# Starting the expert tiles before the routing is finished

## The chip, the cores and the metric

The kernel runs on one NeuronCore of a Trainium2 chip. The metric is the device time of one execution in microseconds; a median of several runs is given where there are several.

## The reference

The input is 16 batches of 512 tokens of width 128, in float32. Two sublayers follow each other, each with a layernorm ahead of it, a layernorm behind it and a residual added:

```
x = x + layernorm(attention(layernorm(x)))     # 16 heads of 8, softplus on q and k,
                                               # linear: cumulative sums of k*v and k
x = x + layernorm(ffn(layernorm(x)))           # 8 experts, each token takes its top 2
    logits = x @ gate_w.T ; probs = softmax(logits) ; the two largest
    h = gelu(x @ w1[e].T + b1[e])  (128 -> 512) ; y = h @ w2[e].T + b2[e]  (512 -> 128)
    out = sum over the two choices of y * prob
```

## The kernel before, in words

**Attention stage.** `run_steps` goes through 22 steps. A step handles several batches at once, each at another phase; `OFFSETS` gives the lag of each phase: E (layernorm, lag 0), F (q, k, v and softplus, 1), M (cumulative products, 2), O (output transposed and projected, 3), W (variance for the layernorm, 4), Q (residual, 4), R (routing, 5) and S (scatter, 6). So batch 15 has its products in step 17, and steps 18 to 21 hold only the ends of the pipeline: projection of batch 15, residuals of 14 and 15, routing of 13 to 15, scatters of 12 to 15. Within a step the order on each engine is written out by hand, and engines meet at semaphores only.

**Routing (phase R).** ScalarE writes the normalised rows of a batch (L503), TensorE transposes them (L665), ScalarE copies them (L508), TensorE computes the logits (L682). VectorE takes the largest eight and their indices (L905 to L916), makes a one-hot form (L918 to L924), TensorE counts ranks with triangular products (L714 to L718), and VectorE adds them to the running count `base` of each expert and so gets the slot of each token and choice (L943 to L953). GpSimd then scatters the rows to a bucket per expert in HBM, in eight indirect DMAs a batch, one of 128 rows each (L1148). The tiles `rows`, `slot` and `x1` have two buffers, by the parity of the batch.

**Table.** When all slots are known, VectorE works out how many tiles of 256 rows each expert has, and for each of the 71 tiles its expert `ex_i` and its first row `row_i` (17 operations, L998 to L1016). SyncE stores pad rows behind the end of each bucket (L340), waits for pads, table and all scatters (L342 to L345), and loads rows.

**Expert stage.** `run_tiles` goes through 71 tiles: four written out, a loop, three written out. TensorE in tile i does `rows_T(i)` (two transposes), `up(i-1)` (twelve products of 256 columns) and `down(i-2)` (eight products). ScalarE copies the transposed rows into a high part (L550) and then runs the four Gelus of tile i-1 (L561). VectorE in tile i copies the expert's weights (L1031, L1035), works out the destinations (L1040, L1044), subtracts the low part (L1047) and then adds the bias to the output of tile i-2 (`finish`, L1055). GpSimd sends the output rows to their places with two indirect DMAs a tile (`send`, L1179). Four buffers (`RING`) hold rows, outputs and destinations; L1043 waits until the sends of tile i-4 have landed. The transposed rows have two PSUM banks, as have the outputs (L204).

**End.** For each batch the two chosen outputs are loaded, weighted with the probabilities, normalised and added to the residual. The probabilities (L1020 to L1024) come ahead of the tiles; their exponential is L544.

Of the kernel before, what the change touches and what calls it, by code (L numbers as in the profile page):

```python
# [50 lines left out]
STEPS = B + 6  # L51
TABLE_OPS = 17
# [13 lines left out]
def build(nc, x, params, w1, wexp, pad, out):  # L66
# [6 lines left out]
    with ExitStack() as ctx:  # L73
# [85 lines left out]
        ge, gen = (t[:, 0:MOE_TILES * E].rearrange("p (i e) -> p i e", e=E) for t in (f_exp, f_ln))  # L159
        cmp32 = f_abs[:, 0:E * 32].rearrange("p (e b) -> p e b", e=E)  # L160
# [38 lines left out]
        y0_ps, y2_ps, half_ps = (small[:, D + HV + k * 2 * NT:D + HV + (k + 1) * 2 * NT] for k in range(3))  # L199
        rden = kv_ps[1][:, 0:NT * H].rearrange("p (c h) -> p c h", c=NT)  # L200
        inter_ps = small[:, D:D + HV]
# [35 lines left out]
        table, pads_in = sem("table"), sem("pads_in")  # L237
# [47 lines left out]

        def run_tiles(eng, tile):


            for i in range(RING):
                tile(i, i, 0)  # L290
            with eng.Fori(1, MOE_TILES // RING) as t:
                for q in range(RING):
                    tile(RING * t + q, q, t)
            for i in range(MOE_TILES // RING * RING, MOE_TILES):
                tile(i, i % RING, i // RING)

# [6 lines left out]
        def _(sp):  # L303
# [11 lines left out]
            def step(at):  # L315
# [6 lines left out]
                if "Q" in at:  # L322
                    j, p, r = at["Q"]
                    first = tile_of(sp, j)
                    if isinstance(j, int) and j == 0:
                        sp.wait_ge(w1_lo, 2)
                    wait(sp, x1_done, j * NT + NT)
                    sp.dma_start(x1_all[:, bass.ds(first, NT), :], x1[p][:]).then_inc(x1_kept[p], 16)
                if "O" in at:
                    j, p, r = at["O"]  # L330
                    first = tile_of(sp, j)
                    wait(sp, x1_done, (j - 1) * NT)
                    sp.dma_start(xr[p][:], x_v[:, bass.ds(first, NT), :]).then_inc(xr_in[p], 16)

            run_steps(sp, step)

            sp.wait_ge(table, 1)
            for e in range(E):
# [3 lines left out]
            sp.wait_ge(pads_in, 16 * (E + 1))  # L342
            sp.wait_ge(table, TABLE_OPS)
            for p in range(2):
                sp.wait_ge(scattered[p], (B // 2) * 2 * NT * 16)  # L345
# [8 lines left out]
            run_tiles(sp, load_rows)  # L354
# [74 lines left out]
        def _(act):  # L429
# [18 lines left out]

            def step(at):
# [12 lines left out]
                if W_ and not (isinstance(W_[0], int) and W_[0] >= B):  # L462

                    act.wait_ge(a_mm, W_[0] + 1)
                    for c in range(NT):
                        act.activation(squares[:, c, :], out_ps[:, c * D:(c + 1) * D], ACT.Square, scale=D ** -0.5,
                                       accum_out=mv["a"][:, c, 1:2]).then_inc(stat["a"], 1)
# [32 lines left out]
                if R:  # L500
                    j, p, r = R
                    wait(act, scattered[p], r * 2 * NT * 16)
                    normalise("ar", NT, lambda c: rows[p][:, c, 0:D], lambda c: x1[p][:, c, :], rows_done)  # L503
                    act.activation(rows[p][:, :, D], token[:, bass.ds(tile_of(act, j), NT)], ACT.Copy
                                   ).then_inc(token_done, 1)
                    act.wait_ge(x2T_mm, j + 1)
                    wait(act, logit_mm, j)
                    act.activation(xn2T[:], out_ps[:], ACT.Copy).then_inc(x2T_sb, 1)  # L508
# [10 lines left out]
                if O:  # L519
                    j, p, r = O  # L520
                    act.wait_ge(oT_mm, j + 1)
                    wait(act, a_mm, j)
                    act.activation(oT[:], out_ps[:], ACT.Copy).then_inc(oT_sb, 1)
# [5 lines left out]
                if R:  # L529
                    j, p, r = R  # L530
                    act.wait_ge(route, j * 10 + 5)
                    act.activation(top_all[:, bass.ds(tile_of(act, j), NT), :], top[:], ACT.Copy
                                   ).then_inc(top_kept, 1)
# [9 lines left out]
            act.wait_ge(below_top, 1)  # L543
            act.activation(etop_all, etop_all, ACT.Exp).then_inc(exp_done, 1)  # L544
            act.preload_act_table(ACT.Gelu_apprx_tanh)
            def tile(i, q, r):
# [3 lines left out]
                act.activation(xgT_hi[p][:], gT_ps[p][:, 0:T], ACT.Copy).then_inc(gT_sb, 1)  # L550
# [13 lines left out]
            run_tiles(act, tile)  # L564
# [3 lines left out]
            act.preload_act_table_set("natural_log_exp_and_others")  # L568

# [33 lines left out]
        def _(pe):  # L603
# [37 lines left out]

            def step(at):
# [16 lines left out]
                if R:  # L659
                    j, p, r = R  # L660
                    pe.wait_ge(rows_done, j * NT + NT)

# [569 lines left out]
```

## Time and profile before

| | |
|---|---|
| median of 3 runs | 742.73 us (740.22 to 744.10) |
| the profiled execution | 738.57 us, span 736.5 us |
| granted TensorE clock, mean | 0.902 |
| TensorE busy (products) | 563.4 us, 76% |
| VectorE busy | 535.6 us, 73% |
| ScalarE busy | 442.7 us, 60% |
| GpSimd busy | 448.0 us, 61% |
| DMA queues of SyncE / of GpSimd | 41.60 MB / 17.06 MB |

The shares are means over stages of different kinds: attention to about 372 us, then routing's end, scatters and table to about 423 us, the expert tiles to about 671 us, and the end. Engines in rows are named PE (TensorE; PEld its weight loads), DVE (VectorE), ACT (ScalarE), POOL (GpSimd) and SPq (SyncE's queue). An issued DMA's row on POOL shows how long the engine took to issue it, not how long the data moved. Text in square brackets is the idle time before the row and what ended it.

### The profile page before, as it was taken

The numbers are of one execution on the slowest core, as the hardware profiler recorded it, in microseconds if no ns is written. First come the engines' busy times: TensorE is split into PE (matmuls) and PEld (weight loads), VectorE is DVE, ScalarE is ACT, GpSimd is POOL, SyncE is SP. The second block draws the span as 40 slices with busy tenths as digits, with TensorE's granted clock in tenths as the row PEclk, the third lists the DMA queues.
The fourth block names the chain that finished last, engine by engine and source line by source line (L and its number), as shares of the span: only waits on it lengthen the run. The fifth ranks groups of instructions, "written<-read, shape, count | busy, mean of one in ns | idle before, by whom it ended". The sixth has DMA issues, their size and how long they took to land.

```text
span 736.5 us, 16200 instructions
## 1 busy us (share of the span) xinstructions
PE 563.4 (76%) x3734; PEld 447.4 (61%) x3735; DVE 535.6 (73%) x1794; ACT 442.7 (60%) x1373; POOL 448.0 (61%) x354
## 2 busy tenths in 40 slices
PE   2488888888888888888753099999999999994000
PEld 1255555555555555555443099999999999994000
DVE  2698999989899999899953555555565555552898
ACT  4786668777578777665232155555555555552775
POOL 0455556878878888788856536666666666664000
PEclk9699999999999999999965589999999999998555
DMA  9100111112222112211221322222222222212774
GB/s 349 35 16 0 44 44 54 52 41 74 71 63 65 42 48 72 72 51 52 65 67 62 111 74 83 70 76 83 65 72 77 65 78 81 72 57 76 239 240 147
DMA packets 53025, 59.02 MB, mean 80 GB/s; under 512 B 7388, under 2 KB 42337, under 8 KB 52736
## 3 DMA queue, kind: packets, MB, share of 16 engines
q1 hardware_dynamic: 44352, 41.60, 18.5%
q0 software_dynamic: 8640, 17.06, 7.2%
q8 instruction: 11, 0.18, 0.1%
q14 instruction: 22, 0.18, 0.1%
HBM read 31.98 MB, written 23.37 MB: 75 GB/s over the span
## 4 chain that ended last, share of the span: by engine, by line
PE 35%; DVE 8%; issue 3%; ACT 2%; DMA 2%; POOL 2%; DVEq 1%; SPq 0%; POOLq 0%; ACTq 0%
PE small L756 8%; PE out_ps L756 8%; PE kv_ps L744 2%; PE kv_ps L745 2%; PE kv_ps L746 2%; PE qk_ps L744 2%; PE qk_ps L745 2%; PE qk_ps L746 2%; POOL bucket L1148 1%; DVE rows L1103 1%; PE st_ps L733 1%; PE xv_ps L733 1%; PE st_ps L682 1%; DVE xn L1077 1%; DVE f_relu L1084 1%
## 5 line engine op out<-in xcount | busy, mean ns | idle before, releaser
L1179 POOL DMA_INDIRECT ychoice<-f_abs,dest x142 | 158.1, 1113 | 98.5 <-issue 72.7
L1137 POOL TENSOR_TENSOR kv<-qk,vx 128x1024 f32<-128x1024 f32 x64 | 127.1, 1988 | 58.5 <-PE kv_ps L633 42.6
L1148 POOL DMA_INDIRECT bucket<-rows,slot x128 | 125.6, 982 | 42.4 <-issue 41.6
L633 PE MATMUL kv_ps<-kv,par 128*128 128x512 f32 x256 | 125.9, 615 | 1.6 <-DVE o L937 1.6
L861 DVE TENSOR_REDUCE num<-prod 128x144 f32<-128x1152 f32 (+1 forms) x64 | 93.2, 1456 | 0.5
L826 DVE TENSOR_TENSOR prod<-kv_ps,qk 128x512 f32<-128x512 f32 x128 | 83.6, 681 | 10.8 <-PE kv_ps L633 10.5
L756 PE MATMUL out_ps<-W,f_exp 128*128 x576 | 70.0, 274 | 0.0
L756 PE MATMUL small<-W,f_ln 128*128 x560 | 68.1, 274 | 0.0
L756 PEld LDWEIGHTS out_ps<-W,f_exp 128*128 128x128 f32 x576 | 67.3, 191 | 0.0
L633 PEld LDWEIGHTS kv_ps<-kv,par 128*128 128x128 f32 x256 | 45.7, 197 | 34.5 <-issue 34.5
L756 PEld LDWEIGHTS small<-W,f_ln 128*128 128x128 f32 x560 | 65.5, 191 | 0.0
L561 ACT ACTIVATE f_exp<-kv_ps,prod 128x256 f32<-128x256 f32 x144 | 56.6, 474 | 12.5 <-PE kv_ps L746 12.5
L561 ACT ACTIVATE f_ln<-qk_ps,prod 128x256 f32<-128x256 f32 x140 | 54.9, 475 | 10.4 <-PE qk_ps L746 10.4
L1160 POOL TENSOR_TENSOR qkT<-f_ln,f_relu 128x1024 f32<-128x1024 f32 x16 | 37.7, 2356 | 27.8 <-ACT f_ln L485 25.9
L1035 DVE CAST we<-w_parts 128x1024 fp32r x71 | 50.5, 711 | 1.8 <-PE kv_ps L746 0.8
L550 ACT ACTIVATE xgT_hi<-xv_ps 128x256 fp32r<-128x256 f32 x36 | 13.9, 385 | 57.4 <-PE xv_ps L733 57.4
L1031 DVE COPY prod<-W 128x134 f32 x71 | 16.5, 233 | 43.2 <-DVE f_abs L1055 41.4
L744 PE MATMUL kv_ps<-xgT_lo,we 128*128 128x256 f32 x144 | 44.3, 308 | 0.4 <-DVE xgT_lo L1047 0.4
L744 PE MATMUL qk_ps<-xgT_lo,we 128*128 128x256 f32 x140 | 42.7, 305 | 0.0
L626 PE MATMUL small<-state,qkT 128*128 128x144 f32 x96 | 23.8, 331 | 23.1 <-DVE state L851 23.1
L649 PE MATMUL qk_ps<-xnT,par 128*128 128x512 f32 x64 | 35.2, 676 | 8.2 <-ACT xnT L538 8.2
L745 PE MATMUL kv_ps<-xgT_hi,we 128*128 128x256 f32 x144 | 41.3, 287 | 0.0
(186 smaller groups left out, 1426.8 us busy)
## 6 DMA issues: line engine op xcount, KB each, us to landing
xe<-bucket SPq DMA_DIRECT2D x36, 132.0 KB
xn<-bucket SPq DMA_DIRECT2D x35, 132.0 KB, 2.2
xe<-in_x SPq DMA_DIRECT2D x16, 256.0 KB, 3.7
xr<-in_x SPq DMA_DIRECT2D x16, 256.0 KB, 3.3
x_all<-x SPq DMA_DIRECT2D x16, 256.0 KB, 2.5
qkT<-ychoice SPq DMA_DIRECT2D x16, 256.0 KB, 2.9
out<-rows SPq DMA_DIRECT2D x16, 256.0 KB, 2.4
W<-in_wexp SPq DMA_DIRECT2D x1, 2584.0 KB, 10.9
```

What stands on the lines that cost most here:

```text
L561: act.activation(hid[p][:, f, :], h_ps(p, f), ACT.Gelu_apprx_tanh, bias=we[q][:, B1_AT + f:B1_AT + f + 1]).then_inc(h_done, 1)
L633: pe.matmul(kv_ps[k][:], tri_s, kv[c % 2][:, k * 512:(k + 1) * 512], start=True, stop=True).then_inc(cum, 1)
L744: pe.matmul(h_ps(p, f), w_hi, xgT_lo[p][:], start=True, stop=False)
L745: pe.matmul(h_ps(p, f), w_lo, xgT_hi[p][:], start=False, stop=False)
L756: m = pe.matmul(y_ps[p][:, k * D:(k + 1) * D], hid[p][:, f, k * P:(k + 1) * P], w2, start=(f == 0), stop=(f == FC - 1))
L826: v.tensor_tensor(prod[c % 2][:, hs, 0:DH, 0:DH], kv_ps[k][:].rearrange("p (h e d) -> p h e d", h=8, d=DH), qk[p][:, c, 0:D].rearrange("p ...
L861: v.tensor_reduce(num[:, c], prod[c % 2][:, :, :, 0:parts], AX, ALU.add).then_inc(m_red, 1)
L1035: v.tensor_copy(we1[q % 2][:], w1_parts[:, bass.ds(e, 1), :, :].rearrange("p a k f -> p (a k f)")).then_inc(we_done, 1)
L1137: gp.tensor_tensor(kv[c % 2][:].rearrange("p (h e d) -> p h e d", h=H, d=DH), qk[p][:, c, D:2 * D].rearrange("p (h d) -> p h d", h=H)[:, : ...
L1148: gp.indirect_dma_start(out=bucket, out_offset=bass.IndirectOffsetOnAxis(ap=slot[p][:, n:n + 1], axis=0), in_=rows[p][:, n // 2, :], in_of ...
L1160: gp.tensor_tensor(qkT[p][:], f_ln[:], f_relu[:], ALU.add).then_inc(soft_sum, 1)
L1179: gp.indirect_dma_start(out=ychoice, out_offset=bass.IndirectOffsetOnAxis(ap=dest[q][:, k:k + 1], axis=0), in_=yv[q][:, k, :], in_offset=N ...
```

## The change

The loop now has 18 steps. `first_tiles` builds, from the counts of batches 0 to 11 (kept in `cnt_early` after step 16), a table of the first 40 tiles, taking of each expert only tiles that these counts fill; 12288 rows make at least 40 such tiles. The tile loop starts with it, and its first 28 tiles are written out. Beside them each engine gets pieces of what steps 18 to 21 did, by dictionaries from tile number to piece. Batch 12 is scattered ahead of the first send; batches 13 to 15 are scattered one indirect DMA a tile, in tiles 3 to 26. A second table of 19 operations for tiles 40 to 70 stands on VectorE in tiles 22 to 24, the pad stores on SyncE in tiles 28 to 35, and a wait for second table, pads and all scatters before row load 40. The transposed rows and the outputs have one PSUM bank each, as the other banks serve the remaining pieces; the waits of `rows_T` and `down` change with it. Gelu and the layernorm's logarithm need different function tables on ScalarE, so the pieces `guess_late` switch there and back. The exponential and the probabilities move behind the last tile.

```diff
-STEPS = B + 6
-TABLE_OPS = 17
+STEPS = B + 2
+EARLY = B - 4
+FULL = 40
+OPEN = 28
+FIRST_OPS, REST_OPS = 14, 19
...
-        gT_ps, y_ps = (xv_ps, st_ps), (out_ps, small)
+        gT_ps, y_ps = xv_ps, small
...
+        def run_tiles(eng, tile, beside, count, rest=None):
+            for i in range(count):
+                tile(i, i % RING, i // RING)
+                if i in beside:
+                    beside[i]()
+            for first, end in ((count, FULL), (FULL, MOE_TILES)):
+                if first == FULL and rest:
+                    rest()
+                if first < end:
+                    with eng.Fori(first // RING, end // RING) as t:
+                        for q in range(RING):
+                            tile(RING * t + q, q, t)
...
SyncE
+            sp.wait_ge(first_table, FIRST_OPS)
+            sp.wait_ge(xnT_mm, B)
             for p in range(2):
-                sp.wait_ge(scattered[p], (B // 2) * 2 * NT * 16)
+                sp.wait_ge(scattered[p], (EARLY // 2) * 2 * NT * 16)
...
+            beside = {3: lambda: keep_x1(late(B - 2)), 12: lambda: keep_x1(late(B - 1))}
+            for e in range(E):
+                beside[OPEN + e] = lambda e=e: pad_rows_of(e)
...
ScalarE
+            def guess_late(j):
+                act.preload_act_table_set("natural_log_exp_and_others")
+                guess(act, "ar", j)
+                act.preload_act_table(ACT.Gelu_apprx_tanh)
+            beside = {1: lambda: rows_copy(late(B - 3)), 2: lambda: attention_copy(late(B - 1)), 3: squares_and_top,
+                      4: lambda: guess_late(B - 1), 7: lambda: rows_late(B - 2), 9: lambda: rows_copy(late(B - 2)),
+                      10: lambda: guess_late(B), 11: lambda: keep_top(late(B - 2)), 15: lambda: rows_late(B - 1),
+                      17: lambda: rows_copy(late(B - 1)), 19: lambda: keep_top(late(B - 1))}
...
TensorE
-                wait(pe, gT_lo, i - 1)
+                wait(pe, gT_lo, i)
...
-                wait(pe, y_done, i - 1)
+                wait(pe, y_done, i)
...
+            beside = {0: lambda: rows_transposed(late(B - 3)), 1: logits_and_attention, 2: lambda: projection(late(B - 1)),
+                      4: lambda: ranks(late(B - 3)), 8: lambda: rows_transposed(late(B - 2)),
+                      9: lambda: logits_of(late(B - 2)), 12: lambda: ranks(late(B - 2)),
+                      16: lambda: rows_transposed(late(B - 1)), 17: lambda: logits_of(late(B - 1)),
+                      20: lambda: ranks(late(B - 1))}
...
VectorE
+            first_tiles()
+            refine(B - 2, apart_late)
+            residual(late(B - 2))
...
+            beside = {0: lambda: x1_sums(B - 2), 2: lambda: largest_of(B - 3), 3: lambda: choices(late(B - 3)),
+                      5: lambda: slots_of(late(B - 3)), 6: lambda: refine(B - 1, apart_late),
+                      7: lambda: residual(late(B - 1)), 8: lambda: x1_sums(B - 1), 10: lambda: largest_of(B - 2),
+                      11: lambda: choices(late(B - 2)), 13: lambda: slots_of(late(B - 2)),
+                      14: lambda: refine(B, apart_late), 18: lambda: largest_of(B - 1),
+                      19: lambda: choices(late(B - 1)), 21: lambda: slots_of(late(B - 1)), 22: rest_counts,
+                      23: rest_experts, 24: rest_rows, 25: logits_below_top}
+            run_tiles(v, tile, beside, OPEN)
...
+            probabilities()
...
GpSimd
+            send_rows(B - 4, range(2 * NT))
...
+            beside = {}
+            for n in range(2 * NT):
+                for k in range(3):
+                    beside[3 + 2 * NT * k + n] = lambda j=B - 3 + k, n=n: send_rows(j, (n,))
+            run_tiles(gp, send, beside, OPEN)
```

The pieces named there (`rows_of`, `rows_copy`, `squares_of`, `keep_top`, `attention_copy`, `rows_transposed`, `logits_of`, `ranks`, `attention_transposed`, `projection`, `refine`, `residual`, `largest`, `indices`, `choices`, `slots_of`) are the old instructions of the phases put into functions. `send_rows(j, choices)` waits for batch j's slots, indices, token numbers and rows and issues the scatters of the given choices.

## Rows read from the trace of the kernel before

**Rows 1.** Busy time by stretch: from:to, length, busy us (instructions), granted clock, DMA.

```profile
180.00:230.00 50.00, 43.28 (x218) 27.05 (x216) 44.06 (x150) 37.09 (x117) 39.94 (x29) 0.97 0.18 55
...
372.00:423.00 51.00, 14.56 (x92) 11.80 (x92) 23.36 (x129) 12.28 (x36) 31.81 (x32) 0.52 0.25 83
...
500.00:560.00 60.00, 60.00 (x525) 60.00 (x524) 34.71 (x103) 33.68 (x87) 39.12 (x35) 1.00 0.26 75
```

**Rows 2.** Timeline, last step to first tile: start, us, engine, line, names, idle before.

```profile
372.41 0.22 DVE L953 TENSOR_REDUCE slot<-psel 128x8 int32<-128x64 f32 x1
...
373.50 1.13 DVE L885 SCALAR_TENSOR_TENSOR x<-out_ps,nw_ar,xr 128x128 f32<-128x128 f32 x4
...
374.66 0.87 DVE L398 BATCH_NORM_STATS2 st_r<-x 128x6 f32<-128x128 f32 x4
...
421.02 1.47 SPq L351 DMA_DIRECT2D xe<-bucket  x2
...
423.13 0.66 PE L733 MATMUL xv_ps<-par,xe 128*128 128x128 f32 x2 [18.38 <-DMA xe<-bucket]
```

**Rows 3.** Chain of waits around the first tiles: start, us, what.

```profile
417.91 2.30 DMA bucket<-rows,slot
...
431.59 0.22 PE st_ps L733 x2
```

**Rows 4.** Timeline of the table, the pads and the table switch.

```profile
406.56 0.43 DVE L1000 TENSOR_TENSOR f_abs<-cnt,par 128x256 f32<-128x256 f32 x1
...
406.85 1.28 ACT L545 ACT_TABLE_LOAD   x1
...
407.30 8.88 SPq L340 DMA_DIRECT2D bucket<-pad_rows  x8
...
407.99 0.75 DVE L1005 TENSOR_TENSOR f_exp<-par,tend 128x568 f32<-128x568 f32 x1
...
412.68 0.27 DVE L1016 CAST ex_i<-ex_min 128x71 int32<-128x71 f32 x1
```

**Rows 5.** Timeline, TensorE's pieces that move, in one step and in the hole.

```profile
342.15 0.63 PE L665 MATMUL out_ps<-par,rows 128*128 128x128 f32 x4
...
344.01 1.03 PE L682 MATMUL st_ps<-par,xn2T 128*128 128x8 f32 x8 [0.35 <-DVE state L851]
...
348.30 1.16 PE L699 MATMUL out_ps<-w_oc,oT 128*128 128x128 f32 x8
...
349.29 0.19 PE L714 MATMUL st_ps<-hot_b,tri_b 128*128 128x8 bf16 x2
...
376.93 1.87 PE L682 MATMUL st_ps<-par,xn2T 128*128 128x8 f32 x8 [0.69 <-ACT xn2T L508]
```

**Rows 6.** Timeline, VectorE's routing of batch 15.

```profile
402.27 0.19 DVE L905 COPY logit<-st_ps 128x32 f32<-128x32 f32 x1 [6.41 <-PE st_ps L682]
...
403.71 0.23 DVE L918 TENSOR_TENSOR hot<-par,topi 128x64 f32<-128x64 f32 x1
...
404.79 0.19 DVE L943 TENSOR_TENSOR pos<-st_ps,base 128x32 f32<-128x32 f32 x1 [0.63 <-PE st_ps L718]
```

**Rows 7.** Timeline, one tile of the expert stage.

```profile
500.23 0.38 PE L733 MATMUL st_ps<-par,xn 128*128 128x128 f32 x2
...
502.53 0.42 DVE L1047 TENSOR_TENSOR xgT_lo<-st_ps,xgT_hi 128x256 fp32r<-128x256 f32 x1
...
503.67 0.38 PE L733 MATMUL xv_ps<-par,xe 128*128 128x128 f32 x2
```

**Rows 8.** GpSimd's transfers: grouped; min/median/max ns of one; one in the timeline.

```profile
L1179 POOL DMA_INDIRECT ychoice<-f_abs,dest x128 | 143.7, 1122 | 77.6 <-issue 66.8 <-DVE dest L1044 9.1 <-DVE f_abs L1055 1.7
...
L1179 POOL DMA_INDIRECT ychoice<-f_abs,dest x142: 982/984/1501, 432.9 to 674.5; - x142
...
L1148 POOL DMA_INDIRECT bucket<-rows,slot x32: 953/959/1445, 373.4 to 417.9; - x32
...
368.05 0.95 POOL L1148 DMA_INDIRECT bucket<-rows,slot  x1 [0.30 <-issue]
```

More of the change, by code:

```diff
@@ L284, in run_steps, with late @@
                 step(stages(i, i // 2, i % 2))
[L286 to L293, printed above, removed]
+                if i in between:
+                    between[i]()
+        def run_tiles(eng, tile, beside, count, rest=None):
[10 more added lines that the diff above has]
+                            tile(RING * t + q, q, t)
             for i in range(MOE_TILES // RING * RING, MOE_TILES):
                 tile(i, i % RING, i // RING)
+        def late(j):
+            return j, j % 2, j // 2
         def h_ps(p, f):
@@ L461, in step @@
                     act.activation(e_shift[:], e_sum[:], ACT.Copy, scale=-1 / D).then_inc(stat["e"], 1)
[L462 to L467, printed above, removed]
+                if W_:
+                    squares_of(W_)
                 if F:
@@ L500, in step @@
                 if R:
[L501 to L508, printed above, removed]
+                    rows_of(R)
+                    rows_copy(R)
                 if F:
@@ L659, in step @@
                 if R:
-                    j, p, r = R
-                    pe.wait_ge(rows_done, j * NT + NT)
-                    wait(pe, x1_done, (min(j + 2, B) if isinstance(j, int) else j + 2) * NT)
-                    for c in range(NT):
-                        m = pe.transpose(out_ps[:, c * P:(c + 1) * P], rows[p][:, c, 0:D], idn)
-                    m.then_inc(x2T_mm, 1)
+                    rows_transposed(R)
                 if F:
@@ L862, in summed, with refine, residual @@
                                 AX, ALU.add).then_inc(m_red, 1)
+            def refine(j, where=apart):
+                newton_apart("ar", j, mv["ar"][:, :, 1], mv["ar"][:, :, 0], -1.0, 1, 2 * NT, where)
+            def residual(at):
+                j, p, r = at
+                hold(v, (newton["ar"], j * 6 + 6), (xr_in[p], r * 16 + 16), (x1_kept[p], r * 16),
+                     (rows_done, (j - 1) * NT))
+                for c in range(NT):
+                    v.scalar_tensor_tensor(x1[p][:, c, :], out_ps[:, c * D:(c + 1) * D], nw["ar"][:, 4, c:c + 1],
+                                           xr[p][:, c, :], ALU.mult, ALU.add).then_inc(x1_done, 1)
@@ new lines, in largest, with indices @@
+            def largest(at):
+                j, p, r = at
+                v.wait_ge(logit_mm, j + 1)
+                v.tensor_copy(logit[:], logit_ps).then_inc(route, 1)
+                hold(v, (route, j * 10 + 1), (top_kept, j))
+                for c in range(NT):
+                    v.max(top[:, c, :], logit[:, c, :]).then_inc(route, 1)
+            def indices(at):
+                j, p, r = at
+                hold(v, (route, j * 10 + 5))
+                for c in range(NT):
+                    m = v.max_index(topi[:, c, :], top[:, c, :], logit[:, c, :])
+                    m.then_inc(route if c < NT - 1 else meta, 1)
@@ L880, in step @@
                 if Q:
[L881 to L886 removed]
+                    residual(Q)
                 k1_product(at, 2)
@@ L1028, in tile, with x1_sums, largest_of @@
+            def x1_sums(j):
+                v.wait_ge(x1_done, j * NT + NT)
+                for c in range(NT):
+                    tile_sums(v, "r", c, x1[j % 2][:, c, :])
+                means(v, "r", j)
+            def largest_of(j):
+                largest(late(j))
+                indices(late(j))
+            v.wait_ge(w1_lo, 2)
+            first_tiles()
+            refine(B - 2, apart_late)
+            residual(late(B - 2))
             def tile(i, q, r):
@@ L1173, in _, with send_rows @@
             run_steps(gp, step)
+            def send_rows(j, choices):
+                at = late(j)
+                gp.wait_ge(slots, j * 4 + 4)
+                gp.wait_ge(meta, j * 2 + 2)
+                gp.wait_ge(token_done, j + 1)
+                gp.wait_ge(rows_done, j * NT + NT)
+                scatter(at, choices)
+            send_rows(B - 4, range(2 * NT))
             def send(i, q, r):
```

388 lines of the change are left out of this document (236 added, 152 removed).

## The prediction

> **What bounds the kernel now.** I read three views in this order. First the busy time by stage [rows 1]: from 372 to 423 us TensorE is busy 14.6 of 51 us, at a granted clock of 0.52; deep in the expert stage, 500 to 560 us, it is busy throughout (60.0 of 60) at 1.00, and every other engine has idle time (GpSimd, the fullest, is busy 39.1). So there is a hole between the attention stage and the expert stage, and the expert stage is bound by TensorE alone. Then the timeline over the hole [rows 2]: VectorE ends the last attention step (batch 12's slots) at 372.63, and the first expert tile is transposed at 423.13. The 50.5 us between are the routing of batches 13 to 15, the table, and the scatters. Last, the chain of waits [rows 3]: what ends the hole isn't the table, done at 412.95 [rows 4], but GpSimd's last scatter (issued 417.91, landed 2.30 us later). In the expert stage one tile takes 3.44 us: the transposes that begin a tile start at 500.23 and at 503.67 [rows 7], and TensorE has no empty moment between.
>
> **The change, part by part.**
>
> *The hole.* After the change the loop ends at 372.63 as now, and the first table follows at once. Its fourteen operations (one is the count, taken a step earlier): the compare and its sum 0.46 each with the gap (0.43 by [rows 4]), two of 64 elements some 0.25 each, a minimum 0.2, four over 320 elements instead of 568, read between 0.43 (256 elements) and 0.75 (568), so 0.53 each, and four narrow ones at 0.2 to 0.27. Sum 4.6 us: table at 377.2. Now 2.9 us pass from the landed scatter (420.2) to the first transpose (423.13) [rows 2, 3]; the same chain of register load, row load and landing puts the first transpose at 377.2 + 2.9 = 380.1. The scatters of batches 0 to 11, which the load waits for, are out by then (the last is issued at 368.05 [rows 8] and lands 2.3 us later). The start moves 43.0 us forward. Bounds: 41 to 45.
>
> *The head, tiles 0 to 2.* TensorE here also transposes batch 13's rows and batch 15's attention output, and computes logits and the projection. At the half clock that the hole leaves, [rows 5] give 1.87 for logits (1.03 at full clock), some 1.1 for each four transposes (0.63), and the projection is 1.16 plus two bias products of some 0.4, to twice that. That is 6 to 7 us. The logits in tile 1 wait for ScalarE's copy, which stands in its queue behind the first tile's four Gelus: an estimate of 2 us in which TensorE has nothing. ScalarE and VectorE also put the batch 13 normalisation and refine plus residual (372.63 to 374.63 now, 2.0 [rows 2]) ahead of tile 0; that lies beside the first row loads. I take 8.5 (bounds 5 to 12), so tile 3 starts 34.5 us earlier than its 431.59 now [rows 3].
>
> *Tiles 3 to 26, TensorE's and VectorE's side.* TensorE gets transposes twice (0.5 to 0.63), logits twice (1.03) and ranks three times (0.5) [rows 5]: 4.7 us with nothing beside it. VectorE: in a tile it ends the low part at 502.95; the next transposes, which wait for it after the change, start at 503.67, with their weights 0.1 earlier [rows 7]. An insertion stands ahead of a low part, so it costs what it has over some 0.6 us, unless TensorE is itself kept in that tile. By [rows 2, 6] the pieces are: largest and indices 1.4 (402.27 to 403.71), choices 0.45, slots 0.8, refine 0.85, residual 1.13, sums 1.25. Where TensorE has no piece of its own beside them the excess is 0.85 twice and 0.2 five times. The second table stands in tiles 22 to 24 in pieces of 2.5, 1.85 and 1.5 us (worked out as above): 4.1 over. Together 6.9 us. TensorE and VectorE alone thus make these 24 tiles 11.6 us longer, 3.92 a tile.
>
> *Tiles 3 to 26, GpSimd's side.* This is the part that I let decide. GpSimd sends two outputs a tile, mean 1.122 us of one, and stood idle 0.6 before one on average (77.6 us before 128); between two that follow at once it is 0.30 [rows 8]; now one scatter a tile comes between them, at least 0.96 and 0.30 again. Undisturbed: 2 x 0.98 + 0.96 + 3 x 0.30 = 3.82 us. But sends take 0.98 to 1.44, and 1.122 on average, in the tile loop, and the scatters that ran beside the table reached 1.445 where the median is 0.959 [rows 8]. In today's tile this lengthening is 2 x 0.14 = 0.28 with GpSimd sending two thirds of the time; sending four fifths of it, 0.35. So 4.17 us a tile against TensorE's 3.44: 24 x 0.73 = 17.5 us. The output ring has four buffers, and VectorE's destination of tile i waits until tile i-4 is sent; by [rows 7] and the 2.3 us of landing the slack in it is about 1.2 us. What remains is 16.3 us, more than the 11.6 of the other two engines, which then fall into GpSimd's time and don't add. Bounds: 9.1 (3.82 a tile; then the 11.6 decides) and 28 (the two added).
>
> The Trainium skill ("GPSIMD Engine Reference", section 1, Specifications) says that GpSimd's SBUF interfaces are shared with VectorE, with contention from VectorE instructions in a 2-port mode or with two SBUF inputs. The 0.98 and 1.44 of [rows 8] agree with it; without that rule the tile would cost 3.82 and the excess would be set by the other two engines.
>
> *Single PSUM banks.* The transposes now wait for the previous tile's low part and the down product for the previous tile's copy. Both come before they are needed in an undisturbed tile: the low part by 0.6 us [rows 7], the copy during the next up product. Cost 0, at most 0.2 a disturbed tile, inside the bounds above.
>
> *ScalarE's table switches.* Two pairs of 1.28 us [rows 4] with two small activations, 3.2 us each time. The cover is ScalarE's idle time; they delay the high part by 2 us where some 1.4 are free. 0 while GpSimd is the bound, else 0.6 each.
>
> *Pads.* Eight pad stores cost SyncE 8.88 us in all now [rows 4], and come in tiles 28 to 35, one per tile of 3.44 us, while row loads run tiles ahead. 0; bounds 0 to 2.
>
> *The end.* The exponential and the probabilities move behind the last tile, 0.7 on ScalarE and 1.6 on VectorE. They lie beside the last sends and first output loads, some 8 us. 0. If that cover were gone it would be 2.3.
>
> **Sum.** 43.0 - 8.5 - 16.3 = 18.2 us less. Against the profiled execution: 738.57 (span 736.5) less 18.2 is 720.4. The median of the runs, 742.73, lies 4.2 above that execution; I take the difference off the median: **724.5 us**.
>
> **Rivals.**
>
> A. *The scatters hide.* GpSimd keeps its 3.82 or less a tile, or its backlog is soaked up, and only TensorE and VectorE count. For: 3.82 is below 3.92; GpSimd is idle 0.6 before a send now. Against: of these 0.6 at least 0.30 stays, and the long sends are there. Gain 34.5 - 9 = 25.5 to 23, less if the table's pieces bite: 718. With the head at its low end: 714.
>
> B. *The ring makes it serial.* Each late send holds VectorE's destination, that holds the low part and the transposes, and the insertions add to it rather than fall into it. For: the path from a destination to its send spans four tiles with little slack. Against: worked through, it is some 14 of the 16.7 us that four GpSimd-bound tiles take. Gain 34.5 - 16.3 - 11.6 = 6.6: 736.
>
> C. *Slower: the half clock.* TensorE starts tile 0 after a hole, and then stalls in every tile. If the clock stays at its lower level (1.2 GHz) a tile costs near 6.7 instead of 3.44 us; what is gained is eaten when it stays so for more than about ten tiles, and over all of tiles 3 to 26 the kernel takes 742.7 - 34.5 + 78 = 786. Against: from 180 to 230 us TensorE was busy 43.3 of 50 and the clock was 0.97 [rows 1], and 3.44 of 4.17 is no less busy.
> The Trainium skill ("TensorE: Matmul & The Clock Gate", Part 1) puts it so: "the default state is throttled, and activity releases the throttle"; the 0.52 of the hole and the 1.00 of the expert stage agree [rows 1].
>
> D. *It doesn't start early*: some wait in the new order (a semaphore reached only by an insertion later in another queue) holds the first tiles until routing is over. I followed each inserted wait to a piece at least as early in its engine's order and found none. 740.
>
> **Chances.** Forecast 0.50; A 0.27; B 0.15; C 0.05; D 0.03. The range reaches from A's low end to B: 713 to 736. What this kernel's measurement can tell from no change is about 0.5%, 3.7 us. Faster: forecast, A and nearly all of B, 0.91; same: the rest of B and D, 0.04; slower: C, 0.05.
>
> **What would show it.** First transpose near 380; tile 3's near 397; between there and tile 27 a mean of about 4.1 us a tile, GpSimd with idle pieces of 0.30 only and VectorE's destination waiting for the sends' landing; from tile 28 on 3.44 again; clock 0.9 or more after the head. If VectorE's destination never waits and GpSimd shows longer idle pieces, A is right. If tiles take over 4.5 us, B. I am wrong altogether if the clock is at 0.5 beyond 400 us, or if the first transpose comes after 390.

## The result, and the profile after

The changed kernel takes **723.26 us** (median of 4 runs, 721.39 to 725.59) against 743.41 (740.22 to 744.29) of the kernel before: a ratio of 0.974, 95% interval 0.970 to 0.978. The forecast was 724.5.

The profiled execution took 725.59 us, span 723.5. Busy time by stretch, with the columns of [rows 1]:

```profile
372.00:384.00 12.00, 0.77 (x18) 0.70 (x18) 10.58 (x33) 4.68 (x16) 7.16 (x7) 0.70 0.19 53
384.00:398.00 14.00, 12.39 (x76) 11.33 (x77) 6.61 (x35) 5.38 (x13) 2.80 (x4) 0.77 0.31 92
...
415.80:513.70 97.90, 88.77 (x772) 86.27 (x772) 58.83 (x221) 53.13 (x136) 75.95 (x73) 1.00 0.33 96
560.00:620.00 60.00, 59.27 (x510) 58.38 (x509) 35.75 (x103) 33.24 (x85) 37.31 (x35) 1.00 0.24 67
```

The hole of [rows 1], 51 us with TensorE busy for 14.6, has shrunk to some 8 us between the last slots and the first transposes. In its place stands a stretch of 98 us in which TensorE is busy for 91% of the time at the full clock. GpSimd, issuing for 76 of the 98 us, is what bounds it. Late tiles (560 to 620) show TensorE 0.7 us short of the 60.00 of before.

The timeline from the end of the loop to the third tile:

```profile
374.61 0.69 DVE L1065 TENSOR_TENSOR o<-num,kv_ps 128x512 f32<-128x512 f32 x1
...
375.76 0.22 DVE L1011 TENSOR_REDUCE slot<-psel 128x8 int32<-128x64 f32 x1
375.90 0.42 DVE L1117 TENSOR_TENSOR kv<-cnt_early,par 128x256 f32<-128x256 f32 x1
...
380.33 0.18 DVE L1142 CAST ex_i<-ex_of 128x40 int32<-128x40 f32 x1
...
383.87 0.66 PE L820 MATMUL xv_ps<-par,xe 128*128 128x128 f32 x2 [11.23 <-DMA xe<-bucket]
...
389.49 1.06 PE L728 MATMUL st_ps<-par,xn2T 128*128 128x8 f32 x8 [1.44 <-ACT xn2T L503]
...
397.61 0.38 PE L820 MATMUL xv_ps<-par,xn 128*128 128x128 f32 x2
```

The table runs from 375.90 to 380.51, 4.6 us. The first transpose follows 3.4 us later, 7.9 us after the last slots of the loop, where [rows 2] have 50.5. In the head TensorE stands empty for 1.44 us at the logits, for ScalarE's copy.

GpSimd's timeline, inside its full stretch and at its end:

```profile
440.02 0.99 POOL L1375 DMA_INDIRECT ychoice<-f_abs,dest  x1 [0.30 <-issue]
441.32 0.99 POOL L1375 DMA_INDIRECT ychoice<-f_abs,dest  x1 [0.30 <-issue]
442.61 1.11 POOL L1334 DMA_INDIRECT bucket<-rows,slot  x1 [0.30 <-issue]
444.02 0.99 POOL L1375 DMA_INDIRECT ychoice<-f_abs,dest  x1 [0.30 <-issue]
...
507.26 1.19 POOL L1334 DMA_INDIRECT bucket<-rows,slot  x1 [0.30 <-issue]
...
512.76 0.98 POOL L1375 DMA_INDIRECT ychoice<-f_abs,dest  x1 [0.31 <-issue]
515.85 0.98 POOL L1375 DMA_INDIRECT ychoice<-f_abs,dest  x1 [2.10 <-issue]
```

From 415.76 to 513.74 every gap is 0.30 or 0.31, the price between two that follow at once [rows 8]. Send, send, scatter recur without a pause. The first idle piece (2.10) comes only after the last scatter, once the backlog is gone.

The list of waits, 397 to 520 us (engine, line, waited for: us in all, times, longest):

```profile
DVE dest L1222 <- DMA ychoice<-f_abs,dest: 19.9, 19, 3.0
PE xv_ps L820 <- DVE xgT_lo L1225: 10.2, 13, 2.1
```

And links of the chain of waits (start, us, what), the last of them at the longest hold, where the transposes of tile 32 come 5.73 us after those of tile 31:

```profile
473.46 2.27 DMA ychoice<-f_abs,dest
...
485.79 4.27 DMA ychoice<-f_abs,dest
...
497.93 3.54 DMA ychoice<-f_abs,dest
...
510.05 4.04 DMA ychoice<-f_abs,dest
...
514.18 0.10 DVE dest L1222
514.28 0.41 DVE xgT_lo L1225
514.69 0.04 issue
514.73 0.44 PE xv_ps L820 x2
```

This is the path that the forecast described: a send that lands late holds VectorE's destination four tiles on, that holds the low part behind it, and that the transposes. In the kernel before, VectorE's destination waited so twice, 1.2 us in all:

```profile
DVE dest L1044 <- DMA ychoice<-f_abs,dest: 1.2, 2, 0.7
```

The forecast took 2.3 us for a landing. The sends that were waited for landed 2.3 to 4.4 us after their issue began, the one of the longest hold after 4.04. In a second profile of the same kernel the same send (the second output of tile 27, for the destination of tile 31) landed after 2.4 us at the most:

```profile
506.51 0.99 POOL L1375 DMA_INDIRECT ychoice<-f_abs,dest  x1 [0.30 <-issue]
...
508.92 0.16 DVE L1222 TENSOR_TENSOR dest<-second,xn 128x2 int32<-128x2 f32 x1 [0.55 <-DMA ychoice<-f_abs,dest]
```

and there the transposes of tile 32 came 3.44 us after those of tile 31. This one hold is as large as the 2.3 us by which the two profiles differ in tiles 3 to 33 (table below). Landings of over 3 us also occur without the late scatters (3.3 us ahead of tile 28's destination and 3.6 ahead of tile 43's in the first kernel of the experiments). What makes a landing long is not shown.

**Where the time went**, from the two profiles. The starts of the tiles' transposes give each stretch; for tiles the excess over 3.44 us each is given. Before the loop's end all executions differ: VectorE's last product of the attention output (`o`) starts between 370.7 and 376.8 us over all runs, whatever the kernel. After has it at 374.61 (shown above), before at 371.26:

```profile
371.26 0.69 DVE L937 TENSOR_TENSOR o<-num,kv_ps 128x512 f32<-128x512 f32 x1
```

From it to the first transpose it is 51.9 us before, 9.26 after.

| | forecast | profile of after | a second profile of after |
|---|---|---|---|
| start moves forward, seen from the attention stage's end | 43.0 | 42.6 | 42.6 |
| head, tiles 0 to 2 | -8.5 | -5.4 | -5.6 |
| tiles 3 to 33 (the forecast's term was for tiles 3 to 26) | -16.3 | -17.5 | -15.2 |
| tiles 40 to 70 | 0 | -2.3 | -2.3 |
| end | 0 | -1.0 | -0.2 |
| attention stage ended later | | -3.3 | -0.2 |
| span shorter by | 18.2 | 13.0 | 19.1 |

The profiled execution of after is 2.3 us above its median, that of before 4.8 below the one measured with it; 13.0 and these make the 20.2 between the medians. In the forecast's own 24 tiles, from the transposes of tile 3 to those of tile 27, the excess is 14.1 us (a mean of 4.03 us a tile) and 13.6 in the second profile; the rest up to tile 33 is backlog.

### The profile page after: what moved, and what is told of

Its sections match the earlier page's. It is cut to its first block and busy times, and to the rows that moved or that the text cites. A ratio compares the mean times of both kernels' runs of the same rounds, so it can differ in the third digit from the quotient of the medians.

```text
span 723.5 us, 15830 instructions
## 1 busy us (share of the span) xinstructions
PE 563.7 (78%) x3734; PEld 445.8 (62%) x3735; DVE 537.9 (74%) x1812; ACT 446.5 (62%) x1377; POOL 444.6 (61%) x354
## 5 line engine op out<-in xcount | busy, mean ns | idle before, releaser
L1375 POOL DMA_INDIRECT ychoice<-f_abs,dest x142 | 152.3, 1072 | 89.5 <-issue 84.0
L1334 POOL DMA_INDIRECT bucket<-rows,slot x128 | 128.0, 1000 | 37.1 <-issue 32.9
L923 DVE TENSOR_TENSOR prod<-kv_ps,qk 128x512 f32<-128x512 f32 x128 | 83.7, 682 | 11.2 <-PE kv_ps L705 11.1
L612 ACT ACTIVATE xgT_hi<-xv_ps 128x256 fp32r<-128x256 f32 x71 | 27.3, 385 | 97.1 <-PE xv_ps L820 97.0
L843 PE MATMUL small<-W,f_exp 128*128 x576 | 70.1, 274 | 0.7 <-DVE f_abs L1233 0.7
L843 PEld LDWEIGHTS small<-W,f_exp 128*128 128x128 f32 x576 | 67.4, 191 | 0.9 <-issue 0.9
L1233 DVE TENSOR_TENSOR f_abs<-small,prod 128x256 f32<-128x256 f32 x71 | 30.0, 422 | 44.8 <-PE small L843 44.5
L623 ACT ACTIVATE f_ln<-qk_ps,prod 128x256 f32<-128x256 f32 x140 | 55.1, 474 | 11.3 <-PE qk_ps L833 11.2
L1213 DVE CAST we<-w_parts 128x1024 fp32r x71 | 52.1, 734 | 0.8 <-issue 0.2
```

The lines of the kernel that those rows point to most:

```text
L623: act.activation(hid[p][:, f, :], h_ps(p, f), ACT.Gelu_apprx_tanh, bias=we[q][:, B1_AT + f:B1_AT + f + 1]).then_inc(h_done, 1)
L843: m = pe.matmul(y_ps[:, k * D:(k + 1) * D], hid[p][:, f, k * P:(k + 1) * P], w2, start=(f == 0), stop=(f == FC - 1))
L923: v.tensor_tensor(prod[c % 2][:, hs, 0:DH, 0:DH], kv_ps[k][:].rearrange("p (h e d) -> p h e d", h=8, d=DH), qk[p][:, c, 0:D].rearrange("p ...
L1213: v.tensor_copy(we1[q % 2][:], w1_parts[:, bass.ds(e, 1), :, :].rearrange("p a k f -> p (a k f)")).then_inc(we_done, 1)
L1334: gp.indirect_dma_start(out=bucket, out_offset=bass.IndirectOffsetOnAxis(ap=slot[p][:, n:n + 1], axis=0), in_=rows[p][:, n // 2, :], in_of ...
L1375: gp.indirect_dma_start(out=ychoice, out_offset=bass.IndirectOffsetOnAxis(ap=dest[q][:, k:k + 1], axis=0), in_=yv[q][:, k, :], in_offset=N ...
```

## The experiments

The theory: in tiles 3 to 33 GpSimd's turns decide, at about 4.1 us a tile; the other engines' pieces fall into that time; and the ring of four output buffers is what carries GpSimd's lateness to TensorE. The rivals: A, TensorE's and VectorE's own pieces make the excess; B, the two add. Beside that there were a term sized wrongly (the head) and one not foreseen (tiles 40 to 70).

The runs were made in three groups, each on another chip with the kernel before measured beside it: 738.14 us with the first four, 739.08 with the next four, 739.46 with the last three, and 743.41 with the first result. So times of different groups are compared by their ratio to before, or by the stretches of the profiles.

**Without the 24 late scatters**

```
-            for n in range(2 * NT):
-                for k in range(3):
-                    beside[3 + 2 * NT * k + n] = lambda j=B - 3 + k, n=n: send_rows(j, (n,))
...
```

This kernel leaves out the rows of three batches, so its output is not the reference's. The rest of its edit keeps the second table and the waits in step with that and stores a filling once at the start.

> The changed kernel without the 24 scatters of batches 13 to 15 (their rows are left out of the buckets, the second table counts batches 0 to 12 only, and their outputs come from a filling stored at the start). All other pieces and all 71 tiles stay. Theory (GpSimd's serial issue time is what lengthens the tiles with a scatter beside them): from tile 3 to tile 33 the changed kernel took 120.7 us against 103.2 at 3.44 a tile; now only the pieces of TensorE and VectorE are left, 7 to 11 us, so 110 to 114 us and some 8 us less than the changed kernel: about 715 us. GpSimd then has idle pieces, and VectorE's destination waits for no landing. Rival (scatters hide, the pieces on TensorE and VectorE are the cost): tiles as long as in the changed kernel, 722 to 724 us.

716.42 us, ratio 0.967 (0.959 to 0.974). Tiles 3 to 33 are 11.2 us over 3.44 each, 6.3 less than in the first profile of after (17.5) and 4.0 less than in the second (15.2). The list of waits, 397 to 660 us:

```profile
PE xv_ps L829 <- DVE xgT_lo L1237: 7.0, 16, 1.5
...
DVE dest L1234 <- DMA ychoice<-f_abs,dest: 4.2, 7, 1.3
```

The destination's waits fall from 20.8 us (20 times, same stretch, in after) to 4.2. So the scatters do decide, as the theory has it. The pieces of TensorE and VectorE alone cost 11.2, where the forecast had worked out 11.6.

**Batches 13 to 15, two scatters a tile in twelve tiles**

```
+            for k, first in enumerate((5, 13, 21)):
+                for n in range(NT):
+                    beside[first + n] = lambda j=B - 3 + k, n=n: send_rows(j, (2 * n, 2 * n + 1))
```

> The same 24 scatters, but two a tile in twelve tiles (5 to 8, 13 to 16, 21 to 24) instead of one in each of 24. Theory: GpSimd's work is the same but the tiles in between, in which it has some 0.6 us to spare each, can be used only as far as the ring of four buffers lets GpSimd be late; bursts cost 2 us a tile: 2 to 5 us more than the changed kernel, 726 to 728 us. Rival (pieces on TensorE and VectorE are the cost): no change, 723.

727.92 us, ratio 0.983 (0.975 to 0.991). Tiles 3 to 33 are 22.4 us over, 5 to 7 more than in after. The destination's row of the waits, 397 to 660 us:

```profile
DVE dest L1222 <- DMA ychoice<-f_abs,dest: 23.8, 13, 3.1
```

Two scatters in a tile are worse than one in two: the ring hides a little lateness, not 2.5 us of it.

**The same scatters spread to tile 33, with pauses between**

```
-OPEN = 28
+OPEN = 36
+            places = ((3, 4, 5, 7, 8, 9, 11, 12), (13, 15, 16, 17, 19, 20, 21, 23), (24, 25, 27, 28, 29, 31, 32, 33))
```

> The same 24 scatters over tiles 3 to 33 instead of 3 to 26 (first 36 tiles written out). Theory: GpSimd has 0.6 to 0.9 us to spare in each tile without a scatter, so seven more such tiles inside the stretch give 3 to 5 us: 718 to 720 us. Rival: no change, 723.

719.56 us, ratio 0.973 (0.965 to 0.981), where after had 0.974. The time lies in the expected range, but by luck: tiles 3 to 40 are 18.8 us over against 17.5 and 15.2, so the gain that was expected there did not come. The destination still waits (397 to 660 us):

```profile
DVE dest L1222 <- DMA ychoice<-f_abs,dest: 16.4, 14, 2.7
```

So GpSimd's throughput does not seem to be the whole price. A reading that fits, and that no run takes apart: a scatter ahead of a send makes that one send late by some 1.3 us, and with four buffers there is little slack to take it, also where GpSimd has a pause a tile later. That would be rival B in part. What this kernel did gain is in tiles 40 to 70, 0.15 us over in place of 2.9, and that led to the runs on the loop's place.

**The kernel before, with the single PSUM banks alone**

```
-        gT_ps, y_ps = (xv_ps, st_ps), (out_ps, small)
+        gT_ps, y_ps = (xv_ps, xv_ps), (small, small)
```

> The kernel before with one PSUM bank for the transposed rows and one for the outputs, and the waits of the changed kernel, nothing else. Theory of the prediction (the banks cost nothing in an undisturbed tile): 742 to 744 us, tiles of 3.44 us. Rival (in the changed kernel's tiles from 40 on, one in four takes 3.78 us, because VectorE is late behind the loop's jump and the transposes now wait for it): 17 such tiles of 0.3 to 0.4 us, 5 to 6 us more, 748 to 750 us.

740.43 us, ratio 1.0005 (0.997 to 1.004), and all tiles from 3 to 40 at 3.44. The forecast's 0 holds for undisturbed tiles, and the banks alone make neither the excess nor the 2.9 us of tiles 40 to 70 (0.6 here, as in the kernel before). Whether they have a share in both where VectorE is late is not tested: only with one bank do the transposes wait for the low part of the tile just before, and VectorE is nowhere late enough in this kernel (0.87 us behind the jump, see below).

**The changed kernel once more**

> The changed kernel unaltered, on another chip than its first runs, as the measure for the other three. If the 3.4 us by which its attention stage ended later than before's in the first profiles are scatter between executions, this profile's first transpose comes anywhere from 380 to 384 us while the stretches between transposes repeat to 0.5 us: tiles 3 to 33 at 120.7, tiles 40 to 70 at 106.1. If they belong to the change, the first transpose is at 383.9 again. Ratio to before 0.97 to 0.98.

721.31 us, ratio 0.976 (0.968 to 0.984). The first transpose is at 380.77, so the later end of the attention stage was scatter between executions. Tiles 3 to 33 are 15.2 us over (17.5 in the first profile), where they were expected to repeat to 0.5 us, and tiles 40 to 70 2.9 again, to the hundredth. The first figure is known to some 2 us, the second is the kernel's.

**Forty tiles written out in place of 28**

```
-OPEN = 28
+OPEN = 40
```

> The changed kernel with its first 40 tiles written out instead of 28 (pads stay at tiles 28 to 35), so one loop fewer and another place of the last loop in the instruction stream. In the changed kernel one in four of the tiles from 40 on takes 3.78 us, 2.9 us in all; with 36 written out (the spread scatters) it was 0.15 in all, with one PSUM bank in the kernel before 0.6. Theory (where the loop lies decides how late VectorE's first copy behind the jump is): tiles 40 to 70 at 103.2 to 103.8, so some 2.5 us less than the changed kernel; tiles 3 to 33 as before at 120.7. Rival (it is the second table or the scatters that leave something behind): 106.1 again.

721.10 us, ratio 0.972 (0.965 to 0.979). Tiles 40 to 70 are 0.14 us over. In after, the first VectorE copy behind each jump of the loop, and the transposes that pay for it:

```profile
544.21 0.23 DVE L1209 COPY prod<-W 128x134 f32 x1 [1.21 <-issue]
...
545.68 0.42 DVE L1225 TENSOR_TENSOR xgT_lo<-xv_ps,xgT_hi 128x256 fp32r<-128x256 f32 x1
...
546.15 0.44 PE L820 MATMUL xv_ps<-par,xe 128*128 128x128 f32 x2 [0.17 <-DVE xgT_lo L1225]
```

and with 40 written out, tile 40 and tile 44 (behind the first jump):

```profile
545.16 0.23 DVE L1209 COPY prod<-W 128x134 f32 x1 [0.72 <-DVE f_abs L1233]
...
559.19 0.23 DVE L1209 COPY prod<-W 128x134 f32 x1 [0.99 <-DVE f_abs L1233]
```

1.08 to 1.21 us of idle time every fourth tile (seven times from tile 40 on) mostly makes that tile 3.78 us in place of 3.44; 0.95 to 0.99 costs nearly nothing, 0.87 in the kernel before nothing. The same loop body is slower behind 28 tiles and another loop than behind 40 tiles: not the second table, the pads or the scatters, which all stay, but what is written out ahead of it makes the difference. That it is the loop's place and not the number of loops is likely from the kernel with 36 written out, which still has two loops and 0.95 to 0.98. Why the place matters was not settled. The expected 2.5 us hardly show in the median (721.10 against 721.31 of after on the same chip); the four runs of this kernel lie between 717.95 and 723.85, and in the profiled one, the slowest, the head took 16.1 us against 13.7.

**Eight output buffers**

```
+OUTS = 8
-        yv = [f_abs[:, k * T:(k + 1) * T]... for k in range(RING)]
+        yv = [t[:, k * T:(k + 1) * T]... for t in (f_abs, qkT[0]) for k in range(RING)]
```

with `second`, `dest` and `y_sent` eight too, on top of the 40 tiles written out. The last loop then goes by eight tiles, which touches only tiles from 40 on.

> As the one with 40 tiles written out, and eight instead of four buffers for outputs and destinations (the last loop goes by eight tiles). Theory of the prediction (GpSimd is late only because it is full, and its lateness reaches TensorE only through the ring of four): GpSimd may now be four tiles later, so tiles 3 to 33 cost no more than without the scatters, 11.2 over 30 x 3.44 instead of 17.5, and GpSimd catches up in tiles 33 to 70, where it needs 3.0 to 3.2 of 3.44 us. 6 us less than the 40-tile kernel. VectorE's destination waits for no landing. Rival (scatters cost through something else: DMA traffic, contention on VectorE): 17.5 over again.

711.34 us, ratio 0.960 (0.954 to 0.967), 9.8 us less than with four on the same chip. Tiles 3 to 33 are 10.3 us over in place of 17.7 and tiles 33 to 40 0 in place of 0.6, so by the profiles some 8 of the 9.8 us are the ring's; the rest lies ahead of these tiles, where the two profiles also differ (the head took 14.1 against 16.1). Tiles 40 to 70 are 0.03 over. VectorE's destination waits for no landing at all. The stretch of GpSimd's full use:

```profile
415.80:513.70 97.90, 93.48 (x828) 92.22 (x827) 62.36 (x228) 55.95 (x142) 75.95 (x73) 1.00 0.34 100
```

GpSimd issues the same 73 transfers in the same 75.95 us as in after, and here goes on without a pause until 532 us. TensorE is busy for 93.5 of the 97.9 us in place of 88.8, with VectorE and ScalarE following it (62.4 and 56.0 in place of 58.8 and 53.1): it gets through more tiles in the same time. The work of no engine has changed over the kernel; what changed is how far behind GpSimd may fall. This is the experiment that names the cause: the ring of four turned GpSimd's lateness into TensorE's. With the ring out of the way 10.3 us remain, close to the 11.2 without scatters: TensorE's and VectorE's own pieces, rival A's world.

**Eight buffers and the second table in seven small pieces**

```
-                      19: ..., 21: ..., 22: rest_counts, 23: rest_experts, 24: rest_rows, 25: logits_below_top}
+                      19: ..., 21: ..., 22: counts_a, 23: counts_b, 24: counts_c, 25: experts_a,
+                      26: experts_b, 27: rows_a, 28: rows_b, 29: logits_below_top}
```

> As with eight buffers, and the second table cut into seven pieces of two to four operations in tiles 22 to 28 instead of three pieces in tiles 22 to 24. Theory (a piece on VectorE costs what it has over some 0.6 us of slack): the three tiles of 5.1, 4.6 and 4.6 us become seven of 3.5 to 3.8: 2 to 3 us less than eight buffers alone. Rival (the operations cost their sum wherever they stand): no change.

710.86 us, ratio 0.959 (0.952 to 0.965): the median moves by 0.5 us only, where 2 to 3 were expected. In the profiles tiles 3 to 33 fall from 10.3 to 8.3 us over: the three tiles of 5.25, 4.60 and 4.51 us have become seven of 3.47 to 4.01. The last kernel below repeats it (8.2). The profiled execution, the slowest of its four, had a head of 15.9 us in place of 14.1; why the others do not show the 2 us is not settled.

**The same fine table with four buffers**

> The kernel with 40 tiles written out and four output buffers, with the second table in seven pieces in tiles 22 to 28 (as in the one with eight buffers). Theory (with four buffers GpSimd is full from tile 6 on to about tile 31, so what VectorE saves there isn't TensorE's): tiles 3 to 33 keep their 17.7 us over 30 x 3.44 within 1 us. Rival (VectorE's pieces and GpSimd's lateness add up in TensorE's waits): 2 us less, as the same edit gave with eight buffers.

721.41 us, ratio 0.974 (0.968 to 0.981). Tiles 3 to 33 are 17.8 us over, with the coarse table 17.7. The waits, 397 to 520 us:

```profile
DVE dest L1237 <- DMA ychoice<-f_abs,dest: 22.4, 19, 2.7
...
PE xv_ps L820 <- DVE xgT_lo L1240: 10.3, 14, 1.7
```

In the tiles' excess the same edit is worth 2 us with eight buffers and nothing with four, and the medians with four don't move either (ratio 0.974 and 0.972). That agrees with the forecast's sentence that the pieces of the other engines fall into GpSimd's time and don't add. It is not proof of it: with four buffers this excess is known to some 2 us, as the two profiles of after show, and each kernel has one profile.

**ScalarE's copy of batch 13 ahead of the first tile's Gelus**

```
-            beside = {1: lambda: rows_copy(late(B - 3)), 2: ...
+            beside = {0: lambda: rows_copy(late(B - 3)), 2: ...
```

> The kernel with 40 tiles written out, with ScalarE's copy of batch 13's transposed rows ahead of the first tile's Gelus instead of behind them. Theory (TensorE's 1.4 us wait at the logits of tile 1 is that order, and the clock falls again behind it in some executions): tile 1's wait goes, tiles 0 to 2 take 12 to 13 us instead of 13.7 to 16.3. Rival (the copy wasn't late, the transposes or the clock were): unchanged.

The head takes 10.5 us in place of 16.1 (13.7 in after), shorter than expected. TensorE's timeline:

```profile
386.63 0.28 PE L833 MATMUL kv_ps<-xgT_hi,we 128*128 128x256 f32 x1
386.75 0.95 PE L728 MATMUL st_ps<-par,xn2T 128*128 128x8 f32 x8
387.56 0.63 PE L748 MATMUL out_ps<-par,o 128*128 128x128 f32 x4
388.03 0.38 PE L820 MATMUL xv_ps<-par,xn 128*128 128x128 f32 x2
```

The logits follow the up product with no idle time, and the clock, which had fallen again behind the wait, stayed at its upper level. But the only run took 720.35 us, and tiles 3 to 33 are 19.4 us over in place of 17.7, those from 27 on 5.8 in place of 3.3. That fits a gain of the head given back at the ring, where GpSimd still decides; but the longest hold again goes with a long landing (4.8 us, 3.5 with the copy in its old place), so from one run the two can't be told apart.

**Everything together: eight buffers, fine table, 40 written out, the copy moved**

> Eight output buffers, 40 tiles written out, the second table in seven pieces, and the copy of batch 13 ahead of the first Gelus. Theory: the gains stand in different stretches and add: 1 to 3 us less than the eight buffers with the fine table, 708 to 710 us where that took 711. Rival: the head's wait is covered by the row loads, no change, 711.

**706.52 us** (705.91 to 707.47), ratio 0.9545 (0.949 to 0.961), 4.3 us less than without the copy moved, on another chip (3.1 by the ratios), where 1 to 3 were expected. No run of one reaches into those of the other (705.91 to 707.47, 709.96 to 713.70). Tiles 0 to 2 take 10.5 us, tiles 3 to 33 are 8.2 over, 40 to 70 0.03: with eight buffers the head's gain stays.

## Why the prediction came out, step by step

The mechanism that was to decide, GpSimd's lateness passed on by the ring of four, is the one that the runs show. That the time came out within 1.2 us is in part luck: errors in the head, in the ring's parts, in tiles 40 to 70 and in the end have different signs, and the median of before itself lay between 738.1 and 743.4 us from chip to chip. By the ratio 0.975 was forecast, and 0.974 and 0.976 measured.

**The hole.** 43.0 forecast, 42.6 measured; the table's 4.6 us were met, and the 2.9 us from there to the first transpose were 3.4. In every run with the change the first transpose lies 9.2 to 9.4 us after VectorE's last output product starts.

**The head.** Missed, 8.5 against 5.4 us. The wait at the logits was there (1.44 us, 2 forecast). The term that was mis-sized is TensorE's own work, taken at the half clock: for part of the head the clock was the full one. After's windows:

```profile
387.00:389.00 2.00, 1.05 (x9) 0.84 (x7) 1.54 (x6) 1.62 (x5) 0.00 (x0) 0.99 0.74 231
391.00:394.00 3.00, 3.00 (x17) 3.00 (x16) 0.42 (x1) 1.18 (x3) 0.00 (x0) 0.52 0.16 45
```

0.99 as early as 387, then back at 0.52 (1.2 GHz) after TensorE had stood empty, and 1.00 (2.4 GHz) from 394 on. In three other runs with the same edit it stayed at 0.50 until about 395, and the head took 16 us; the forecast's 8.5 over the 8.3 of before (tile 3's transposes start at 431.43 there; the forecast's 431.59 is their place in the chain of waits) is 16.8. So the estimate held the worse of the two courses. With the wait taken away (last two runs) the granted clock of 384 to 398 was 0.93 and 0.95, where the runs with it had 0.57 to 0.88. In all six of these with a short head it rose by about 387, fell back behind the wait and rose again. The Trainium skill ("TensorE: Matmul & The Clock Gate", Part 1) says that activity releases the throttle; these rows agree.

**Tiles 3 to 26, the other engines.** 11.6 us forecast (its parts, 4.7, 2.7 and 4.1, make 11.5). With GpSimd's lateness out of the way it was 11.2 (no scatters) and 10.3 (eight buffers). The second table's 4.1 us: from the transposes of tile 23 on, three tiles take 5.09, 4.60 and 4.64, which is 4.0 over. That is one tile later than the entries 22 to 24: a piece stands behind its tile's low part, and holds the next one.

**Tiles 3 to 26, GpSimd.** The right mechanism, and 16.3 against 17.5 and 15.2, but made of terms that miss on both sides. In the forecast's own tiles, 3 to 26, it was 14.1 and 13.6. GpSimd's turn in the full stretch, with the columns of [rows 8] (min/median/max ns, first and last start):

```profile
L1375 POOL DMA_INDIRECT ychoice<-f_abs,dest x50: 982/992/1489, 415.8 to 512.8; - x50
...
L1334 POOL DMA_INDIRECT bucket<-rows,slot x23: 955/967/1447, 418.4 to 507.3; - x23
```

22 intervals from scatter to scatter (418.4 to 507.3) are 4.04 us each, 4.17 forecast: sends average 1.02 and scatters 1.08 there, so the lengthening over 3.82 is 0.22 and not 0.35. The assumption that it grows with GpSimd's busy share was wrong: sends average 1.12 before, when GpSimd was less full. The Trainium skill ("GPSIMD Engine Reference", section 1, Specifications) says that GpSimd's SBUF interfaces are shared with VectorE, with contention from VectorE instructions in a 2-port mode or with two SBUF inputs. That some sends take 0.98 us and some 1.49 agrees with it, but no run here varied VectorE's forms alone.

By throughput the full stretch, 50 sends (25 tiles' worth) in 98 us, is 12.0 over 25 x 3.44, and 11.6 in the second profile. The forecast took slack off; in truth 3.6 to 5.5 us came on top (15.2 against 11.6, 17.5 against 12.0). Of these 0.7 lie in tiles 3 to 6, ahead of the full stretch; the other 3 to 5 us are put down to the path through the ring, which is a reckoning from two profiles. It fits the long landings: the slack was worked out with 2.3 us, and the longest hold, the 5.73 us ahead of tile 32, came with one of 4.04, after the last scatter had been issued. So rival B seems to have had a share, some 3 to 5 of its 11.6 us. Two errors of opposite sign made the sum look better than its parts. The stretch also lay at tiles 7 to 31, not 3 to 26: the sends beside which the scatters stand come two tiles and more behind TensorE's transposes.

**Single banks 0**: shown for undisturbed tiles by the kernel before with the banks alone; in disturbed ones not tested. **Pads 0**: tiles 33 to 40 are at 3.44 in after, and with eight buffers those from 27 on. **Table switches 0**: not told apart from the pieces beside them, which in all came out at 10.3 with 11.6 forecast. **The end 0**: 75.0 and 74.2 us from the last tile's transposes to the end, 74.0 before and 73.9 to 74.7 in the other runs. One wait of 0.71 us is new there, of the last down product for the one output bank:

```profile
655.98 0.71 PE L843 MATMUL small<-W,f_exp 128*128 x4 [0.71 <-DVE f_abs L1233]
```

**From tile 28 on 3.44**: wrong twice. The backlog lasted to tile 32, and mostly every fourth tile from 40 on took 3.78, 2.3 us net.

**The rivals.** A's course is what the kernel takes with eight buffers (711.3 us with the loop's place mended too; A had 714 to 718), so it needed something that the change didn't bring. C did not happen: the clock is 1.00 throughout the full stretch though TensorE is empty for 9% of it. The forecast's argument against C called 3.44 of 4.17 us (0.82) no less busy than 43.3 of 50 (0.87). It is somewhat less, but the conclusion held: the measured stretch has 0.91. D did not happen.

## What to carry to other kernels

Work moved beside a stage that is bound elsewhere costs what it does to the engine that issues the transfers, so count that engine's turns per tile; and then ask how many buffers stand between its lateness and the bound engine, for that number decides whether the lateness is hidden or paid. Work out their slack with the long landings (up to 4.8 us here) and not with the usual one (2.3). Spreading late work didn't help here, more buffers did (8 us in the tiles concerned). An improvement elsewhere showed here only once the engine that decides had been cut loose (the head in the time, the fine table in the tiles' excess), so try it behind that.

## What the runs showed of the hardware that was not expected

The same loop body ran differently by its place behind the written-out part. Behind a jump VectorE's first instruction comes after an idle time of 0.87 us in the kernel before, of 0.95 to 0.99 with 36 or 40 tiles written out, and of 1.08 to 1.21 with 28; that is the difference between 0.1 and 2.9 us over 30 tiles.

The head, the same instructions in nine profiles, took 13.7 to 14.2 us in six of them and 15.9 to 16.3 in three, by whether the TensorE clock rose a first time by about 387 us or stayed at its lower level till 395.

A send that was waited for landed 2.3 to 4.4 us after its issue began in the two profiles of after, and one landing, long in one execution and short in the other, was worth 2.3 us of the kernel's time.
